# Attention on one core: the row maximum's diagonal blocks copied by ScalarE, and the normalisation moved from VectorE to ScalarE and GpSimd

### What is the reference?

```python
q = q * dh ** (-0.5)
sim = jnp.einsum('bhid,bhjd->bhij', q, k)
sim = jnp.where(causal_mask, mask_value, sim)
m = jax.lax.stop_gradient(jnp.max(sim, axis=-1, keepdims=True))
e = jnp.exp(sim - m)
num = jnp.einsum('bhij,bhjd->bhid', e, v)
den = jnp.sum(e, axis=-1, keepdims=True) + eps      # eps = 1e-08
out = num / den
```

### What does the change do?

A chunk on the diagonal is replaced by pieces of four heads x 128 keys in one bank. A "diagonal" piece (16 a group) is copied from the bank by ScalarE to one of four buffers in SBUF, masked there by GpSimd, and reduced by VectorE at least five jobs later. A "beside" piece (24 a group) lies below the diagonal and is reduced from the bank, one instruction for four heads. Full chunks (96 a group) stay. The partial maxima of a row go from 4 to 7 places. The turned maxima and the turned windows are copied out of the bank by ScalarE; GpSimd then adds the epsilon, takes the power -1 and multiplies. The jobs are spread anew over the units. The projection weights are loaded at the start of the projection instead of in the first feed-forward layer.

```diff
+def pieces(t):
+    w, a = divmod(t, BT)
+    full = [("full", t, h, c) for h in range(GH) for c in range(w)]
+    before = len(full) * 3 // 4
+    return full[:before] + [("diagonal", t)] + full[before:] + [("beside", t, j) for j in range(a)]
...
+COPIES, FOLD_LAG = 4, 5
...
+def piece_scores(pe, m, s, piece, bank, visit):
...
+    j = a if kind == "diagonal" else piece[2]
+    for h in range(GH):
+        for q in range(0, P, COLS):
+            last = pe.matmul(bank[q:q + COLS, h * P:(h + 1) * P], m.Q[s][0:ROWS, w, h, a * P + q:a * P + q + COLS],
+                             m.K[s][0:ROWS, w, h, j * P:(j + 1) * P], start=True, stop=True)
+    return last
+def piece_maximum(nc, m, s, piece, values):
...
+    part = DIAGONAL_PART if kind == "diagonal" else WINS - 1 + piece[2]
+    return nc.vector.tensor_reduce(rows[:, :, part], values.rearrange("p (h k) -> p h k", h=GH), AX.X, ALU.max)
...
+            def mask_copy(number):
+                nc.gpsimd.affine_select(out=copies[:, number % COPIES, :], in_=copies[:, number % COPIES, :],
+                                        compare_op=ALU.is_ge, fill=NEG, base=0, pattern=[[0, GH], [-1, P]],
+                                        channel_multiplier=1).then_inc(copy_masked, 1)
+            def normalise(at, g, nxt, number, w):
+                wait_alone(pool, taken, taken_done(at, nxt, number) + 1, passed)
+                view = turned[:, :].rearrange("p (t h a f) -> p (t h) a f", t=BT, h=GH, a=2)
+                nc.gpsimd.tensor_scalar(den[:, 0, :], view[:, :, 1, 0:1].rearrange("p n f -> p (n f)"), DEN_EPS, None,
+                                        ALU.add).then_inc(inverted, 1)
...
+                nc.gpsimd.tensor_tensor(den[:, 1, :], den[:, 0, :], minus_one[:, :], ALU.pow).then_inc(inverted, 1)
...
+                nc.gpsimd.tensor_tensor(
+                    m.AT[:, ds(g * QT + w * BT, BT), :].rearrange("p t (h d) -> p (t h) d", h=GH), view[:, :, 0, :],
+                    den[:, 1, :].unsqueeze(2).to_broadcast([P, BT * GH, DH]), ALU.mult).then_inc(normalised, 1)
...
+            def copy(g, nxt, number):
+                n = copies_before(g, nxt, number) + (0 if g is None else COPIES_BEFORE)
+                if not (g is None or first(g)) or n >= COPIES:
+                    act.wait_ge(folded, copies_done(g, nxt, number) - (COPIES - 1))
+                act.wait_ge(job_ready, jobs_done(g, number + 1))
+                nc.scalar.activation(copies[:, n % COPIES, :], bank[number % RING][:, :], ACT.Copy).then_inc(taken, 1)
...
+            def turn_out(at, g, number, w):
+                act.wait_ge(job_ready, jobs_done(at, number + 1))
+                if w or not first(g):
+                    act.wait_ge(normalised, per_group(g, WINS, w))
+                nc.scalar.activation(turned[:, :], bank[number % RING][:, :], ACT.Copy).then_inc(taken, 1)
...
                         nc.scalar.activation(ex[n % ERING][:, 2 * half:2 * half + 2, off:WIN],
                                              score[half][:, :, off:WIN], ACT.Exp).then_inc(exp_done, 1)
+                        jobs_at(half)
...
+            def piece(g, s, number, p):
+                dve.wait_ge(job_ready, jobs_done(g, number + 1))
+                piece_maximum(nc, m, s, p, bank[number % RING][:, :]).then_inc(job_read, 1)
+            def fold(g, nxt, s, number, p):
+                n = copies_before(g, nxt, number) + (0 if g is None else COPIES_BEFORE)
+                dve.wait_ge(copy_masked, copies_done(g, nxt, number + 1))
+                piece_maximum(nc, m, s, p, copies[:, n % COPIES, :]).then_inc(folded, 1)
...
-                nc.vector.tensor_scalar(den[:, 0, :], view[:, :, 1, 0:1].rearrange("p n f -> p (n f)"), DEN_EPS, None,
-                                        ALU.add).then_inc(norm_step, 1)
-                dve.wait_ge(norm_step, start + 1)
-                nc.vector.reciprocal(den[:, 1, :], den[:, 0, :]).then_inc(norm_step, 1)
...
-                chunk_scores(pe, m, s, k, bank[number % RING], visit, COLS).then_inc(job_ready, 1)
```

More of the change, by code:

```diff
@@ L50 @@
 COLS = 32
[L52 to L56, removed]
 RING = 3
 AHEAD = 20
+EARLY_T = 12
 EARLY_JOB = 3
+LAST_CHUNKS = 8
+def pieces(t):
[3 more added lines that the diff above has]
+    return full[:before] + [("diagonal", t)] + full[before:] + [("beside", t, j) for j in range(a)]
+EARLY = [p for t in range(EARLY_T) for p in pieces(t)]
+LATE = [p for t in range(EARLY_T, QT) for p in pieces(t)]
+PIECE_PARTS = WINS - 1 + BT
+DIAGONAL_PART = PIECE_PARTS - 1
+COPIES, FOLD_LAG = 4, 5
+CHUNKS = [(t, h, c, min(WIN, (t + 1) * P - c * WIN))
+          for t in range(EARLY_T) for h in range(GH) for c in range(t // BT + 1)]
+EARLY_CHUNKS = len(CHUNKS)
+assert all(p[0] == "full" for p in LATE[:LAST_CHUNKS])
+CHUNKS += [(*p[1:], WIN) for p in LATE[:LAST_CHUNKS]]
 QROWS = [(0, 3, 0, False), (3, 2, 1, False), (5, 1, 2, False)]
@@ L516, in chunk_scores @@
         pe.wait_ge(m.quarter[s][w], visit * (16 * QDMAS))
[L517 to L520, removed]
+    return pe.matmul(bank[:, 0:width], m.Q[s][0:ROWS, w, h, t % BT * P:(t % BT + 1) * P],
+                     m.K[s][0:ROWS, c, h, 0:width], start=True, stop=True)
 def chunk_maximum(nc, m, s, k, bank, junk):
@@ L536, in on_diagonal @@
     return CHUNKS[k][2] == CHUNKS[k][0] // BT
+def piece_scores(pe, m, s, piece, bank, visit):
+    kind, t = piece[:2]
+    w, a = divmod(t, BT)
+    if piece in (EARLY[0], EARLY[10], EARLY[36], LATE[0]):
+        pe.wait_ge(m.quarter[s][w], visit * (16 * QDMAS))
+    if kind == "full":
+        h, c = piece[2:]
+        for q in range(0, P, COLS):
+            last = pe.matmul(bank[q:q + COLS, :], m.Q[s][0:ROWS, w, h, a * P + q:a * P + q + COLS],
+                             m.K[s][0:ROWS, c, h, :], start=True, stop=True)
+        return last
+    j = a if kind == "diagonal" else piece[2]
+    for h in range(GH):
+        for q in range(0, P, COLS):
+            last = pe.matmul(bank[q:q + COLS, h * P:(h + 1) * P], m.Q[s][0:ROWS, w, h, a * P + q:a * P + q + COLS],
+                             m.K[s][0:ROWS, w, h, j * P:(j + 1) * P], start=True, stop=True)
+    return last
+def piece_maximum(nc, m, s, piece, values):
+    kind, t = piece[:2]
+    w, a = divmod(t, BT)
+    rows = m.part_max[s][:, w * GH * BT:(w + 1) * GH * BT, :].rearrange("p (h a) c -> p h a c", a=BT)[:, :, a, :]
+    if kind == "full":
+        h, c = piece[2:]
+        return nc.vector.tensor_reduce(rows[:, h, c:c + 1], values, AX.X, ALU.max)
+    part = DIAGONAL_PART if kind == "diagonal" else WINS - 1 + piece[2]
+    return nc.vector.tensor_reduce(rows[:, :, part], values.rearrange("p (h k) -> p h k", h=GH), AX.X, ALU.max)
 def project(nc, m, io):
@@ L750, in _, with spread @@
                 sp.wait_ge(stored[s], BLOCKS // 2 * dmas * 16)
+def spread(columns, stream):
+    units = len(columns)
+    weight = [96 + c for c in columns]
+    placed, taken = [], 0
+    for n in range(units):
+        stop = len(stream) if n == units - 1 else round(len(stream) * sum(weight[:n + 1]) / sum(weight))
+        placed.append([(min(k, 2), *job) for k, job in enumerate(stream[taken:stop])])
+        taken = stop
+    return placed
 def attend(nc, m):
@@ L782, in attend, with columns, insert, is_copied @@
         first_unit = [n for n, (w, kb) in enumerate(UNITS) if kb == 0]
[L787 to L795, removed]
-        def unit_of(job):
[L798 to L803, removed]
+        def columns(n):
+            w, kb = UNITS[n]
+            return min(WIN, (w + 1) * WIN - kb * P)
+        stream = [("own", p) for p in LATE[AHEAD:]] + [("next", p) for p in EARLY + LATE[:AHEAD]]
+        jobs = spread([columns(n) for n in range(NU)], stream)
+        def unit_of(job):
+            return next(n for n in range(NU) if any(j[1:] == job for j in jobs[n]))
+        def insert(n, job):
+            at = sum(1 for j in jobs[n] if j[0] < 2)
+            jobs[n].insert(min(at, 2), (1, *job))
+        SPLIT_LATE, SPLIT_EARLY = unit_of(("own", LATE[-1])), unit_of(("next", EARLY[-1]))
+        insert(SPLIT_LATE + 2, ("rows", False))
+        insert(SPLIT_EARLY + 2, ("rows", True))
         for w in range(-1, WINS - 1):
-            jobs[first_unit[w + 1] + 3].append(("window", w))
+            last = jobs[first_unit[w + 1] + (3 if w < 0 else 2)]
+            last.append((max([j[0] for j in last], default=1), "window", w))
         PER_GROUP = sum(len(u) for u in jobs)
-        BEFORE = EARLY_CHUNKS + AHEAD - PROJECTED + 1
+        before = LATE[LAST_CHUNKS:AHEAD]
+        BEFORE = len(before) + 1
+        def is_copied(job):
+            return job[0] in ("own", "next") and job[1][0] == "diagonal"
+        def is_taken(job):
+            return job[0] in ("rows", "window") or is_copied(job)
         def listed(nxt):
@@ L812, in listed @@
             for unit in jobs:
-                kept = [j for j in unit if nxt or j[0] in ("own", "window") or j == ("rows", False)]
```

(98 more changed lines are left out.)

164 lines of the change are left out of this document (83 added, 81 removed).

### What did one profiled run look like?

The page is one execution under the profiler, slowest core; times in us unless marked ns, Lnnn a source line. Parts: engine busy times, 40 slices in busy tenths (PEclk is TensorE's granted clock), DMA queues, the critical chain, the costliest instruction groups (busy, mean ns, idle before and its releaser), DMA issues. The chain is left out here.

```text
span 1307.4 us, 37651 instructions
## 1 busy us (share of the span) xinstructions
PE 1079.4 (83%) x14072; PEld 586.4 (45%) x14072; DVE 931.1 (71%) x2546; ACT 637.0 (49%) x761; POOL 347.5 (27%) x448
## 2 busy tenths in 40 slices
PE   3937056887899999999899999899999999889380
PEld 3836033443344444444444444444444443579270
DVE  4625065788899989999899999899998970256150
ACT  1211011221467767767667767566766779622010
POOL 1648525522110110101101101101111110116486
PEclk9569578999799999999999999999999999985595
DMA  9756444443250120120120020030021000151564
GB/s 314 243 187 96 55 148 145 161 153 129 80 181 6 49 71 3 46 74 3 36 81 8 29 85 10 16 89 19 12 81 30 5 3 2 41 193 70 182 68 56
DMA packets 88310, 106.66 MB, mean 82 GB/s; under 512 B 23624, under 2 KB 77601, under 8 KB 87848
## 3 DMA queue, kind: packets, MB, share of 16 engines
q1 hardware_dynamic: 74752, 87.17, 20.5%
q0 software_dynamic: 12288, 16.22, 7.2%
q10 hardware_dynamic: 1088, 0.79, 0.2%
HBM read 53.94 MB, written 50.86 MB: 80 GB/s over the span
## 5 line engine op out<-in xcount | busy, mean ns | idle before, releaser
L953 ACT ACTIVATE at_e<-at_s 128x1024 f32<-128x1024 f32 (+3 forms) x640 | 540.8, 896 | 247.0 <-PE at_s L1149 246.3
L529 DVE TENSOR_REDUCE pm<-at_b 128x1 f32<-128x512 f32 x714 | 467.9, 685 | 38.9 <-PE at_b L518 37.8
L518 PE MATMUL at_b<-k,q 96*32 96x512 bf16 (+3 forms) x4704 | 388.2, 355 | 15.6 <-DVE pm L530 5.9
L1149 PE MATMUL at_s<-q,k 99*32 99x512 bf16 (+3 forms) x5120 | 352.3, 350 | 12.5 <-issue 6.8
L1112 PE MATMUL at_o<-at_e,v 128*32 128x512 f32 (+3 forms) x2560 | 300.1, 531 | 1.0 <-POOL at_e L926 1.0
L518 PEld LDWEIGHTS at_b<-k,q 96*32 96x32 bf16 x4704 | 130.6, 95 | 266.8 <-DVE pm L529 124.9
L926 POOL TENSOR_SCALAR_AFFINE_SELECT at_e<-at_e 128x256 f32<-128x256 f32 x256 | 102.7, 408 | 510.0 <-ACT at_e L953 506.8
L530 DVE CUSTOM_DVE_ANT_0 at_junk<-at_b,maskneg 128x128 bf16<-128x128 f32 (+1 forms) x462 | 220.5, 484 | 18.6 <-PE at_b L518 13.7
L1149 PEld LDWEIGHTS at_s<-q,k 99*32 99x32 bf16 x5120 | 134.0, 97 | 119.6 <-ACT at_e L953 30.9
L1112 PEld LDWEIGHTS at_o<-at_e,v 128*32 128x32 f32 x2560 | 82.8, 111 | 41.2 <-POOL at_e L926 4.2
L351 DVE TENSOR_TENSOR f_ye<-f_yp,f_be 128x512 f32<-128x512 f32 x32 | 22.1, 690 | 77.4 <-PE f_yp L492 64.4
(11 more groups left out here) (118 smaller groups left out, 942.1 us busy)
## 6 DMA issues: line engine op xcount, KB each, us to landing
slots<-empty SPq DMA_DIRECT2D x16, 516.0 KB, 8.8
f_xe<-slots SPq DMA_DIRECT2D x16, 516.0 KB, 7.2
q_parts<-pr_parts SPq DMA_DIRECT2D x8, 768.0 KB, 5.5
k_parts<-pr_parts SPq DMA_DIRECT2D x8, 768.0 KB, 3.7
q<-q_parts SPq DMA_DIRECT2D x32, 192.0 KB
k<-k_parts SPq DMA_DIRECT2D x32, 192.0 KB
X<-x SPq DMA_DIRECT2D x4, 1024.0 KB, 10.0
sum<-X SPq DMA_DIRECT2D x1, 4096.0 KB, 14.5
```

The source lines that it names most:

```text
L518: last = pe.matmul(bank[q:q + cols, 0:width], m.Q[s][0:ROWS, w, h, t % BT * P + q:t % BT * P + q + cols], m.K[s][0:ROWS, c, h, 0:width], s ...
L529: return nc.vector.tensor_reduce(out, bank[:, 0:width], AX.X, ALU.max)
L953: nc.scalar.activation(ex[n % ERING][:, 2 * half:2 * half + 2, off:WIN], score[half][:, :, off:WIN], ACT.Exp).then_inc(exp_done, 1)
L1149: last = pe.matmul(score[half][k:k + COLS, h, off:WIN], K[s][:, kb // BT, hh, key:key + COLS], Q[s][:, w, hh, off:WIN], start=True, stop=True)
```

### How long did it take before?

| | |
|---|---|
| median of 3 runs | 1316.08 us (1315.19 to 1318.25) |
| profiled execution's own time, and its span | 1309.21 us, 1307.4 us |
| busy over the span | TensorE 1079.4 us, VectorE 931.1 us, ScalarE 637.0 us, GpSimd 347.5 us |
| busy in the 100 us from 450 us on | TensorE 97.95, VectorE 92.78, ScalarE 69.60, GpSimd 13.90 us |
| ScalarE instructions from 350 to 1050 us | 591; a group has 84, so a group takes about 99.5 us |
| from 300 to 950 us: weight loads of the chunks waiting for VectorE's two maximum lines | 105.8 and 59.0 us |
| the same stretch: exponentials waiting for their scores | 205.7 us |

### What did the forecast say?

TensorE's 92 us a group was taken as the bound once VectorE was relieved. Seven groups times 7.5 us give 52 us; with a third given back, 35 us are saved: 1,282 us, range 1,258 to 1,310.

### What happened to the run time?

Run time went up by 0.54%.

The changed kernel takes 1324.01 us against 1317.57 us of the kernel before (medians of 16 runs each): a ratio of 1.0054, 95% interval 1.0036 to 1.0072. It is half a per cent slower, where 35 us less were forecast. The profiled execution took 1323.97 us (span 1322.2 us); the profiled execution of before (1309.21 us) lay 8 us under its median, so that the two traces differ by 14.8 us where the medians differ by 6.4.

What follows compares the result with a forecast made beforehand.

Steps and rivals of the forecast that it cites:

- the relief of VectorE: Attention: accumulator reads, masked diagonal instructions, normalisations and row copies leave VectorE, some 13 us of 92.8 a group, leaving about 80.
- The share given back: Attention groups: a third of the 7.5 us saved is lost to banks waiting for ScalarE behind exponentials, leaving about 5 us.
- VectorE sets the excess and TensorE the floor: Attention group: TensorE's work needs an estimated 92 us of about 99.5; the other 7.5 are waits, mostly for VectorE.
- The reads of the accumulator: VectorE in the attention: 64 reads of 82 ns a group go, 5.2 us.
- the fixed part of a masked instruction: VectorE's diagonal instructions: about 0.15 us fixed in each; 24 of 64 a group go, 3.6 us in all.
- the next limit: Attention group after the change: VectorE needs about 80 us, so TensorE's 92 us is the bound.
- GpSimd has room: Attention: GpSimd can take the work moved to it; no time was set against it.
- TensorE's price: Diagonal pieces on TensorE: columns stay equal, sixteen matmuls of 128 columns take 0.24 us instead of 0.22.
- The strongest way to the other side: ScalarE's copies delay exponentials by 0.6 us in 22 units, 13 us a group, ending near 1,355 us; slower 0.11.

### Why was the prediction wrong?

The forecast was 1,282 us, 35 us less; the changed kernel takes 1324.01 us against 1317.57. Two things have to be explained: why the relief of VectorE brought nothing, and where half a per cent was lost. A group is the attention of four heads, some 100 us. TensorE "stands still" for the time beyond the 89.7 us a group that its columns alone take at 2.4 a ns (granted clock 0.97 to 1.00).

**The main cause: little was saved, and the diagonal pieces' detour took it back.** The prediction let the relief of VectorE save 7.5 us a group, of which the copies by ScalarE would give a third back, 2.5 us. With the diagonal pieces reduced by VectorE straight from their bank, unmasked, and everything else as changed, the kernel took 1305.26 us (0.9905 of before) and a group 98.7 us, against 100.7 before. So the relief saved 2.0 us a group, not 7.5; seven groups of 5.5 us are 38 of the 41 us by which the forecast missed. In the changed kernel such a piece waits in its bank for ScalarE, goes through GpSimd's mask, and is reduced at least five jobs later, and a group takes 101.1 us: this detour gives 2.4 us back. The share given back was wrong, since it is all of the saving, but its size came out as forecast. TensorE stands still before chunks and pieces for 6.7 us a group in the kernel before, 2.0 without the detour, and 5.5 with it.

**The step that failed: "VectorE sets the excess and TensorE the floor".** The prediction put TensorE's waiting at 7.5 us a group, laid it mostly to VectorE, busy 92.8 of 100 us, and let 13 us a group of relief end all of it. The relief was mis-sized: VectorE's busy time fell from 91.9 to 87.0 us a group, by 4.9. The reads of the accumulator were put at 5.2 us, by their durations of 82 ns, but they run beside the next instruction: with a plain maximum in place of the masked one in the kernel before, so that all of them go, VectorE was busy 0.9 us a group less, and the kernel took 1315.33 us (0.9950 to 1.0004 of before). In the same way the fixed part of a masked instruction, 0.15 us by durations, is 0.08 us by start-to-start distances (0.61 us at 512 columns, 0.21 at 128). The excess was more than VectorE's: of the 10.9 us a group that TensorE stands still in the kernel before, 6.7 are before chunks; 2.5 are before scores, about half of it where the program's loop turns, at the end of two of the six groups, some 3.6 us each time; the rest is at turns and products. And TensorE's columns were not the next limit: without the detour the waits before chunks and pieces fell by 4.7 us a group, but the waits elsewhere rose by some 2.5, most of it at the product with the values (1.0 to 2.8 us), which waits for GpSimd. Whether the 4.7 us come from VectorE's relief, from 136 pieces and chunks in the ring instead of 160, or from their new places among the units, was not separated.

The Trainium skill, "Perfetto Trace Analysis", section "Identifying the Most-Contended Engine", says to take the engine with the highest occupancy and optimise it first. By that rule VectorE was the right choice here, as it was the prediction's. The runs bear it out only in part: without the detour VectorE is busy 5.1 us a group less than before, and the group is 2.0 us shorter. The same section says that the matmuls' busy share is not a good measure of how close a kernel is to TensorE's limit; the trace agrees, with 97.95% busy in the kernel before while its streams need 89.7 of 100.7 us.

**The loss of half a per cent falls outside the groups.** The last normalisation stands in series at the end of the attention. It goes through a ScalarE copy and three GpSimd instructions, one of them a power of 2.93 us, and costs 4.1 us more than VectorE's three instructions. The projection's weights, now loaded when that stage starts, delay it by about 1.2 us (TensorE's idle time before it is 51.6 to 51.8 us with the load there, 50.4 to 50.7 without). With these two undone and the groups left as changed, the ratio to before is 1.0008 (0.9984 to 1.0032), against 1.0054 (1.0036 to 1.0072) with them. The prediction had neither term. It said that GpSimd has room, which is true of its load and says nothing of its latency where all others wait.

**TensorE's price was right.** Sixteen matmuls of 128 columns were put at 0.24 us; they took 0.22. An undisturbed unit takes 2.60 us, as before.

**ScalarE's load was not what hurt.** The strongest way to the other side was that copies delay the exponentials by their full length, 13 us a group. TensorE stands still before scores for 2.4 us a group, against 2.5 before. With copies of the same size and place, but from a constant, so that no bank waits for them, a group took 99.1 us, against 98.7 with none: ScalarE at 81% busy costs 0.5 us a group. What costs is what hangs on the copy: the bank, the mask and the later reduction.

**A wait can be moved without gain.** TensorE waits 1.7 us a group for VectorE's split of the maxima, where it waited 0.1 before. With the turns one unit later that wait fell to 0.5 us and the one at the windows' turns rose from 0.9 to 1.7; a group stayed at 101.1 us.

**The normalisation's move is worth nothing in sum.** With VectorE normalising as before and the pieces as changed, the kernel took 1324.06 us: the end 2.8 us shorter, each of groups 2 to 7 0.4 us longer.

**What stays open.** How the detour's cost divides into the held bank, the later fold and GpSimd's mask was not separated. 2.2 us a group of TensorE's standing still ends with a ScalarE copy. The masks also hold up VectorE's split of the early rows' maxima, by about 0.7 us a group (a subtraction of 577 ns instead of 167 and two casts of 358 and 293 instead of 167), and TensorE waits for that split. Of the 5.4 us by which the time after the last exponential grew (185.3 to 190.7 us), 4.1 are the last normalisation; the rest was not followed. And the first projection took 5.48 us instead of 4.22 because TensorE's granted clock rose later (mean 0.50 against 0.78 between 180 and 185 us); why it did was not tested.

### What carries over to other kernels?

Buffers in a short ring are freed by whoever reads them, so a copy to another engine is priced by the time until that engine's fixed order reaches it, behind exponentials of 1.02 us here, not by its own 0.6 us. Price an instruction that is to go by the start-to-start distances around it, not by its duration, and take it away alone before building on the price: 64 reads of 82 ns were worth 0.9 us a group of VectorE's time, not 5.2. A wait that ends is not yet time saved: 4.7 us a group less before the banks made a group 2.0 us shorter. And look at the last and the first round of a pipeline by themselves: an instruction that is hidden 31 times is paid in full the thirty-second.

### What did the runs show of the hardware that was not expected?

VectorE's small instructions waited for GpSimd's mask. Timeline of the changed kernel:

```profile
475.54 0.63 POOL L1025 TENSOR_SCALAR_AFFINE_SELECT at_copies<-at_copies 128x512 f32<-128x512 f32 x1 [0.77 <-ACT at_copies L1081]
...
475.62 0.58 DVE L1191 TENSOR_TENSOR at_left<-at_nm,at_mp 128x16 f32<-128x16 f32 x1
```

and its groups by shape, 450 to 1050 us:

```profile
L1191 DVE TENSOR_TENSOR at_left<-at_nm,at_mp 128x16 f32<-128x16 f32 x6 | 3.5, 577 | 0.0
...
L1189 DVE CAST at_mp<-at_nm 128x16 bf16<-128x16 f32 x6 | 2.1, 358 | 1.8 <-PE at_b L568 1.5
```

A subtraction of 16 elements a partition with two inputs in SBUF takes 577 ns here and ends 0.03 us after the mask that began before it; so do all seven of them from 350 to 1050 us. In the kernel without the masks the same line takes 167 ns, and the cast 167 instead of 358. Reductions were not held up: six reductions of copied pieces that ran beside a mask for over 0.3 us took 672 ns on average, the 89 others from 450 to 1050 us 678. The Trainium skill, "SBUF — State Buffer", section "Who interferes with whom", says that a VectorE instruction with two SBUF inputs contends with a GpSimd instruction that reads SBUF, that a cast can contend in a two-port mode, that whoever issues first blocks the other for the whole instruction, and that a reduction never contends. The trace agrees, with 577 and 358 ns beside a mask and 672 for the reductions.

GpSimd's power on 128 x 16 elements takes 2.93 us, beside 0.27 us for its addition of a constant on as many; VectorE's reciprocal of them took 0.25 us.
